# Product-key loop: low halves, one-hots, shift and gelu placed on other engines, with a semaphore for each step

### What does this kernel compute?

```python
def _L0_ffn_ref(inputs, gamma, beta, w_q, keys, key_in, key_out):   # h=8 heads, nk=64, k=8
    ...
    q = (xn @ w_q.T).reshape(b, n, 2, h, kd).transpose(2, 0, 1, 3, 4)
    sim = jnp.einsum('pbnhd,hkpd->pbnhk', q, keys)
    s, i = jax.lax.top_k(sim, k)
    ...
    all_scores = (sx[..., :, None] + sy[..., None, :]).reshape(b, n, h, k * k)
    all_idx = (ix[..., :, None] * nk + iy[..., None, :]).reshape(b, n, h, k * k)
    scores, pk = jax.lax.top_k(all_scores, k)
    idx = jnp.take_along_axis(all_idx, pk, axis=-1)
    w_down = key_in[idx]
    w_up = key_out[idx]
    o = jnp.einsum('bnd,bnhkd->bnhk', inputs, w_down)
    o = jax.nn.gelu(o, approximate=False) * jax.nn.softmax(scores, axis=-1)
    return jnp.einsum('bnhk,bnhkd->bnd', o, w_up)
```

### Which lines change?

- VectorE computes the low half of groups 1 to 5 and 7 of every tile as bank minus high half. Groups 0 and 6 stay with TensorE and ScalarE.
- The gelu is written back to its PSUM bank, and the product reads it there; the SBUF buffer G is left to the loading of the keys.
- The left one-hots are made in quarters (16 of 64 tokens of a half): three by VectorE, the last by GpSimd, with 16 operations of 128x128 and the indices as a scalar in each partition.
- The constant row that was added to the similarities by a matmul is copied into the PSUM bank by ScalarE ahead of them (seed).
- The indices are held once instead of twice in `cat`, and are turned by eight matmuls of 64 columns of weights instead of four of 128. The cast of the indices (topf) is done by ScalarE.
- VectorE's drains give way to a semaphore for every step, and the steps stand in another order. TensorE's turn and build stand ahead of the experts of their group.

The diff, cut to its core:

```diff
-        shift = c.sb("shift", [P, S], F16)
-        shift_rows = c.sb("shift_rows", [P, P], F16)
+        shift = c.sb("shift", [P, S])
...
-                        act.activation(shift_high[:, n * 512:(n + 1) * 512], psW[:, n, :], ACT.Copy, scale=KS)
-                        act.activation(shift_wide[:, n * 512:(n + 1) * 512], psW[:, n, :], ACT.Copy, scale=KS
-                                       ).then_inc(shift_copied, 1)
+                        act.activation(shift[:, n * 512:(n + 1) * 512], psW[:, n, :], ACT.Copy, scale=KS)
...
+                    def last_lefts(v):
+
+                        pool.wait_ge(catT_ready, v + 1)
+                        wait_count(pool, built, NB * v)
+                        for n in range(MQ):
+                            ins = pool.tensor_scalar(left[:, 1, HM - MQ + n, :], iota128[:], ixT[:, v % 2, n:n + 1],
+                                                     None, ALU.is_equal)
+                        ins.then_inc(last_left_ready, 1)
+
+                    for t in steps:
...
                     def subtract(t, g):
 
-                        if t == 0 and g == 0:
+                        if t == 0 and g == BY_TENSOR[0]:
                             pe.wait_ge(neg_ready, 1)
                         pe.wait_ge(high_ready, NG * t + g + 1)
                         pe.matmul(bank(t, g), neg_ident[:], GP[:, g % RING, 0, :], start=False, stop=True,
                                   skip_group_check=True).then_inc(rest_ready, 1)
...
-                    def build(u, q):
+                    def build(v, q):
 
                         h = q // (NB // 2)
-                        pe.wait_ge(factors_ready, 2 * u + h + 1)
-
-                        wait_count(pe, A_ready, NB * u + q)
+                        if q < NB - 1:
+                            pe.wait_ge(left_ready, (NB - 1) * v + q + 1)
...
-                    def similarities(u, s):
+                    def similarities(u, half):
 
                         pe.wait_ge(y_in[u % RT], 16 * (u // RT + 1))
-
-                        wait_count(pe, sim_copied, 2 * u + s)
-
-                        wait_count(pe, catT_ready, u - LEAD + 3)
-                        cols = slice(s * 512, (s + 1) * 512)
+                        pe.wait_ge(seed_ready, 2 * u + half + 1)
+                        cols = slice(half * 512, (half + 1) * 512)
                         for h in range(DH):
                             for n, (wp, yp) in enumerate(PASSES):
-                                pe.matmul(psS[:], yTp[:, u % RT, yp, h, :], wcp[:, wp, h, cols],
-                                          start=(h == 0 and n == 0), stop=False)
-                        pe.matmul(psS[:], shift_rows[:], shift[:, cols], start=False, stop=True).then_inc(sims_done, 1)
...
+                        pe.wait_ge(cat_ready, v + 1)
+                        wait_count(pe, catT_ready, v)
+
+                        pe.wait_ge(sim_copied, 2 * min(v + 2, NT))
                         for n in range(NC):
-                            mm = pe.transpose(psI[:, n * P:(n + 1) * P], cat[:, n, :, :].rearrange("p s n -> p (s n)"),
-                                              ident16[:])
+                            for s in range(2):
+                                mm = pe.matmul(psS[64 * s:64 * s + 64, n * P:(n + 1) * P], cat[:, n, :], ident16[:],
+                                               start=(n == 0), stop=True, skip_group_check=True)
                         mm.then_inc(cat_turned, 1)
...
-                    def step(t, i, k=None):
-                        k = t % 2 if k is None else k
+                    pe.matmul(psS[:], ident16[:], wcp[:, 0, 0, 0:512], start=True, stop=True).then_inc(bits_set, 1)
+                    for t in steps:
                         for g in range(NG):
-                            if has(t):
-                                experts(t, g, k, i)
                             if g == 1 and has(t + 2):
                                 turn(t + 2)
                             if g % 2 == 1 and has(t + 1):
                                 build(t + 1, g // 2)
+                            if has(t):
+                                experts(t, g)
                             if g >= LAG and has(t):
-                                combine(t, g - LAG, k)
+                                combine(t, g - LAG)
                             if g < LAG and has(t - 1):
-                                combine(t - 1, NG - LAG + g, 1 - k)
+                                combine(t - 1, NG - LAG + g)
                             if g in (3, 5) and has(t + LEAD):
                                 similarities(t + LEAD, g // 5)
-                            if has(before(t, g, 1)[0]):
-                                subtract(*before(t, g, 1))
-                    run(pe, step)
-                    subtract(NT - 1, NG - 1)
+                            if has(t) and g - 1 in BY_TENSOR:
+                                subtract(t, g - 1)
                     for g in range(NG - LAG, NG):
...
+                    def gelu(t, g):
+
+                        act.wait_ge(o_done, NG * t + g + 1)
+                        act.activation(bank(t, g), bank(t, g), ACT.Gelu, scale=1 / KS).then_inc(gelu_done, 1)
...
                     def low(t, g):
 
-                        act.wait_ge(rest_ready, NG * t + g + 1)
-                        act.activation(GP[:, g % RING, 1, :], bank(t, g), ACT.Copy).then_inc(parts_ready, 1)
-
...
+                    def copy_cat(v, s):
+
+                        rows = slice(64 * s, 64 * s + 64)
+                        src = psS[rows, :].rearrange("p (n s m) -> p n s m", n=NC, s=2)[:, :, s, :]
+                        if s == 0:
+                            act.wait_ge(cat_turned, v + 1)
+                            wait_count(act, right_ready, 2 * v - 2)
+                            wait_count(act, last_left_ready, v - 1)
+                        act.activation(ixT[rows, v % 2, :], src[:, 0, P // 2 - MQ:P // 2], ACT.Copy)
+                        ins = act.activation(catT[rows, v % 2, :, :, :],
+                                             src.unsqueeze(3).broadcast_to([64, NC, P // 2, RUN]), ACT.Copy)
+                        if s == 1:
+                            ins.then_inc(catT_ready, 1)
...
+                    def seed(u, half):
+
+                        if u == 0 and half == 0:
+                            act.wait_ge(bits_set, 1)
+
+                        wait_count(act, sim_copied, 2 * u + half)
+                        if half == 0:
+                            wait_count(act, catT_ready, u - 1)
+                        act.activation(psS[:], shift[:, half * 512:(half + 1) * 512], ACT.Copy).then_inc(seed_ready, 1)
...
+                    def index_values(u):
+
+                        act.wait_ge(found, 2 * u + 2)
+                        wait_count(act, chosen_ready, u)
+                        act.activation(topf[:].rearrange("p k r -> p r k"), topi[:], ACT.Copy).then_inc(topf_ready, 1)
...
-                    def product(t, g, k):
+                    def product(t, g):
 
                         dve.wait_ge(gelu_done, NG * t + g + 1)
                         if g == 0:
                             dve.wait_ge(A_ready, NB * t + NB)
-                        dve.tensor_tensor(bank(t, g), G[:, g % RING, :],
-                                          A[:, k, g * JG:(g + 1) * JG, :].rearrange("p j n -> p (j n)"),
+                        dve.tensor_tensor(bank(t, g), bank(t, g),
+                                          A[:, t % 2, g * JG:(g + 1) * JG, :].rearrange("p j n -> p (j n)"),
                                           ALU.mult).then_inc(prod_ready, 1)
 
-                    def factors(u, h, stage, k):
-
-                        ms = slice(h * HM, (h + 1) * HM)
-                        def cells(ap):
-                            return ap.rearrange("p m (c r) -> p m c r", r=RUN)
-                        def count(width):
-                            return (iota128[:, 0:width].rearrange("p (c r) -> p c r", r=RUN).unsqueeze(1)
-                                    .broadcast_to([P, HM, width // RUN, RUN]))
-                        def row(n, width):
-                            return catT[:, k, n, ms, :].unsqueeze(2).broadcast_to([P, HM, width // RUN, RUN])
-                        if stage == 0:
-
-                            dve.wait_ge(catT_ready, u + 1)
-                            wait_count(dve, built, NB * (u - 1) + (NB // 2) * (h + 1))
-                            dve.tensor_tensor(cells(left[:, h]), count(P), row(0, P), ALU.is_equal)
-                        elif stage == 1:
-                            dve.tensor_tensor(cells(right[:, h, 0]), count(NJ), row(1, NJ), ALU.is_equal)
-                        elif stage == 2:
-                            dve.drain()
-                            dve.tensor_tensor(cells(right[:, h, 1]), cells(right[:, h, 0]), row(3, NJ), ALU.mult)
+                    def low(t, g):
+
```

(190 more changed lines are left out.)

256 lines of the change are left out of this document (122 added, 134 removed).

### Where does the old version spend its time?

How to read it: one execution, slowest core, us unless ns; L and a number is a source line. 1 busy time by engine, 2 the same in 40 slices (tenths; PEclk the granted TensorE clock), 3 DMA queues, 4 the chain that set the end, 5 groups by cost and what they waited for, 6 DMA issues and landing times. The chain is left out here.

```text
span 2674.2 us, 76490 instructions; the slowest of 8 cores (2646.2 to 2674.2 us)
## 1 busy us (share of the span) xinstructions
PE 2348.7 (88%) x31464; PEld 1668.2 (62%) x31464; DVE 2088.0 (78%) x6698; ACT 1580.4 (59%) x2554; POOL 218.0 (8%) x196
## 2 busy tenths in 40 slices
PE   3489999999999999967999875899999989679996
PEld 3168888888888888823565552688888854333223
DVE  7798888888888888349698847888888636669875
ACT  4467777777777777644656432577777741026771
POOL 3300000000000000012243330000000000010000
PEclk7599999999999999976899975899999989879998
DMA  8301000000000000010000033000000010021101
GB/s 228 105 36 69 7 8 7 6 7 7 6 7 6 9 6 3 2 56 0 1 1 1 1 79 128 4 7 6 9 7 5 3 33 1 14 82 45 39 16 46
DMA packets 63724, 73.72 MB, mean 28 GB/s; under 512 B 30928, under 2 KB 55568, under 8 KB 61968
## 3 DMA queue, kind: packets, MB, share of 16 engines
q1 hardware_dynamic: 63376, 68.84, 8.6%
HBM read 49.64 MB, written 19.19 MB: 26 GB/s over the span
## 5 line engine op out<-in xcount | busy, mean ns | idle before, releaser
L593 PEld LDWEIGHTS peer0b_psO<-peer_yTp,peer_keyin 128*128 128x128 f16 x6144 | 366.0, 98 | 35.6
L593 PE MATMUL peer0b_psO<-peer_yTp,peer_keyin 128*128 128x128 f16 x6144 | 386.3, 220 | 0.0
L618 PE MATMUL peer0b_psX<-peer_keyout,peer0b_GP 128*128 128x256 f16 x3072 | 378.1, 273 | 0.0
L618 PEld LDWEIGHTS peer0b_psX<-peer_keyout,peer0b_GP 128*128 128x128 f16 x3072 | 285.0, 98 | 33.1
L769 DVE TENSOR_TENSOR peer0b_psO<-peer0b_G,peer0b_A 128x512 f32<-128x512 f32 x256 | 177.6, 694 | 119.0 <-ACT peer0b_G L720 118.9
L720 ACT ACTIVATE peer0b_G<-peer0b_psO 128x512 f32<-128x512 f32 x256 | 152.6, 596 | 136.2 <-PE peer0b_psO L593 135.9
L704 ACT ACTIVATE peer0b_GP<-peer0b_psO 128x512 f16<-128x512 f32 x256 | 153.2, 598 | 131.4 <-PE peer0b_psO L603 130.7
L593 PEld LDWEIGHTS peer1b_psO<-peer_yTp,peer_keyin 128*128 128x128 f16 x3072 | 184.5, 99 | 17.6 <-issue 0.9
L593 PE MATMUL peer1b_psO<-peer_yTp,peer_keyin 128*128 128x128 f16 x3072 | 194.8, 221 | 0.0
L618 PE MATMUL peer1b_psX<-peer_keyout,peer1b_GP 128*128 128x256 f16 x1536 | 189.4, 273 | 0.0
L2132 ACT ACTIVATE attb_pt<-attb_psE 128x512 f32<-128x512 f32 x256 | 139.0, 602 | 79.8 <-PE attb_psE L2076 79.2
(11 more groups left out here) (440 smaller groups left out, 4541.1 us busy)
## 6 DMA issues: line engine op xcount, KB each, us to landing
peer_yTp<-yT_scratch SPq DMA_DIRECT2D x48, 128.0 KB, 2.2
all_x<-in_x SPq DMA_DIRECT2D x4, 1024.0 KB, 12.3
peer0a_raw<-in_key_inT SPq DMA_DIRECT2D x16, 256.0 KB, 3.6
yT_scratch<-peer0a_yTh SPq DMA_DIRECT2D x16, 256.0 KB, 4.0
peer0b_G<-in_key_out SPq DMA_DIRECT2D x16, 256.0 KB, 3.2
keys_scratch<-peer_keyin SPq DMA_DIRECT2D x2, 2048.0 KB, 8.0
keys_scratch<-peer_keyout SPq DMA_DIRECT2D x2, 2048.0 KB, 8.4
peer_keyin<-keys_scratch SPq DMA_DIRECT2D x2, 2048.0 KB, 14.6
```

Of the source, the lines that this page charges most:

```text
L593: mm = pe.matmul(bank(t, g)[:, j * P:(j + 1) * P], keyin[:, kp, at:at + P], yTp[:, t % RT, yp, h, :], start=(j == 0 and h == 0 and n == 0) ...
L618: mm = pe.matmul(psX[:, k, 0:D], GP[:, g % RING, gp, j * P:(j + 1) * P], keyout[:, kp, jj * D:(jj + 1) * D], start=(jj == 0 and n == 0), s ...
```

### What were the times without the change?

| | |
|---|---|
| time, median of 3 runs | 2668.38 us (2655.31 to 2674.11) |
| the profiled execution's own time | 2676.19 us |
| its span on the slowest core | 2674.2 us |
| spans of the 8 cores | 2646.2 to 2674.2 us |
| TensorE (PE) busy | 2348.7 us, 88% of the span |
| VectorE (DVE) busy | 2088.0 us, 78% |
| ScalarE (ACT) busy | 1580.4 us, 59% |
| GpSimd (POOL) busy | 218.0 us, 8% |

### What happened to the run time?

Change in run time: -4.0%.

The changed kernel takes 2567.4 us (median of 10 runs; 2674.5 us before, also 10 runs). The ratio is 0.960, with a 95% interval of 0.957 to 0.963: it is 107 us faster, 4.0%.

The account below looks back on a forecast made before the run. TensorE was taken to bound the kernel before, VectorE after: 29.8 us of work plus 0.7 us of waits give a 30.5 us tile, 0.9 less; 48 tiles save 43 us: 2625 us, between 2588 and 2672 us 8 times in 10.

Parts of the forecast that it names:

- what bounded the kernel before: The loop before the change: TensorE bounds it, busy for 194.58 of 200 us, VectorE for 175.01, ScalarE for 144.73.
- the price of its matmuls: On TensorE: 0.21 us a subtraction, 0.22 a shift; six subtractions and two shifts go, 1.7 us a tile.
- the turn of the indices: On TensorE, once a tile: now eight matmuls, giving back about 0.2 us of the 1.7 us saved.
- the bound moves from TensorE to VectorE: In the loop after the change: VectorE needs 29.8 us a tile, TensorE 29.1, so VectorE becomes the bound.
- Two terms: In VectorE's sum: six low halves at 0.69 us each, 4.1 us more; the drains gone, with no figure given.
- Three smaller terms: In VectorE's tile: left one-hots from 4.57 to 3.43 us, copies in cat 0.5 us, product's read from PSUM 0.2 us.
- 0.7 us of waits on top of VectorE's work: VectorE's waits for the gelu, 2.7 us a tile before, remain where ScalarE switches tables: 0.7 us a tile.
- The way to the other side: GpSimd's one-hots slow VectorE, VectorE and TensorE wait once a tile: 1.5 us more, 32.0 us, 2697 us; slower over 1%: 0.11.

### Why was the prediction wrong?

**The cause.** The kernel is 107 us faster mainly because eight matmuls a tile left TensorE, the matrix engine, which was and stayed the bound of the loop: six that subtract the high half of a product and two that add a constant row, the shift. TensorE's work fell from 30.57 to 28.65 us a tile, 1.92 us, and the tile from 31.42 to 29.45 us, 1.97 us; over 48 tiles that would be 95 us, and the two loops measured 85 us less. Some 10 us more come off the start of the second call; the rest isn't taken apart. When five of the six subtractions were given back to TensorE, the kernel took 2626.2 us, 61 us more than with the whole change, although VectorE had 2.6 us a tile less to do.

**What made room for it.** VectorE could take the six low halves (the rest that f16 leaves of a product) only since its 17 drains a tile had gone. With a drain between two instructions the second started 0.09 us after the end of the first; without one, 0.08 us before it. With them put back, and all else of the change kept, the kernel took 2719.0 us, 154 us more than without and slower than before the change. The relief of TensorE is the gain; the semaphores in place of drains are its condition. Semaphores alone in the kernel before weren't tried. The kernel with five subtractions back is near to that, and what its loops keep of the gain, 18 us, is less than the three matmuls that it still lacks are worth, some 30 us; by this, which is an argument and not a run, the semaphores alone would bring nothing there.

**Right: what bounded the kernel before, and the price of its matmuls.** TensorE at 194.58 of 200 us was named, with 0.21 us for a subtraction, read as the time to the next start and not as its duration of 0.38 us. Five matmuls given back measured 1.06 us, 0.21 each. TensorE's work after was forecast as 29.1 us and measured as 28.65. 0.2 us of that was the turn of the indices, for which 0.2 us more was allowed: eight matmuls of half the columns hold TensorE 0.35 us (503.83 to 504.18 us), where four held it 0.32 (498.79 to 499.11 us). The other quarter of a microsecond isn't assigned.

**Wrong: "the bound moves from TensorE to VectorE".** This is the step that failed. VectorE was forecast at 29.8 us of work a tile, 2.3 more than before, and measured at 28.1, 0.6 to 0.8 more. What the sum left out is overlap. It added durations to a busy time, but neighbouring instructions of VectorE overlap, and busy time counts that once. The durations did grow, by 2.7 us a tile (30.9 to 33.7, from 300 to 900 us). The overlap grew too, by 1.9 us (3.6 to 5.5), and the prediction had that at nothing. Two terms hold it. The low half was priced by its duration, 0.69 us, where its follower starts 0.60 us after it: some 0.5 us for six. And the drains were taken as gaps only, while they also kept instructions from overlapping, inside the time that counts as busy: with the 17 put back the overlap fell from 5.5 to 4.0 us, 1.5 us. Together that is about 2 us, the growth that was measured. VectorE's 28.1 us stay under TensorE's 28.65, so the bound stays where it was.

Three smaller terms were off as well. The left one-hots (comparisons that mark an index in a row of 128) fell by 0.9 us a tile and not 1.1; the copies in cat, estimated at 0.5 us, gave 0.3 (their five groups took 1.4 us a tile, and then 1.1). The 0.2 us for the product's read from PSUM didn't come: 693 ns before, 695 after.

The Trainium skill, Perfetto Trace Analysis, Optimizing Scalar/DVE Operations, says that part of an instruction's profiled latency, the acknowledgement of its write, overlaps with the next instruction. The trace agrees: durations of 0.68 us, starts 0.60 us apart.

**Wrong: 0.7 us of waits on top of VectorE's work.** This step fell with the one before: the waits were added to the wrong engine. When VectorE's low halves were cut to an eighth of their width, TensorE's work stayed at 28.66 us and the tile fell to 28.94 us, with 0.3 us of idle time left. Of the 0.8 us that TensorE idles in the changed kernel, VectorE's lateness accounts for 0.5, nearly all of it at the turn of the indices. The tile is TensorE's work and its waits, 28.65 + 0.8 = 29.45 us, which is 95 us less over 48 tiles; the prediction had 43.

**The way to the other side, GpSimd slowing VectorE and TensorE waiting for VectorE once a tile.** The prediction named these two as what could make the kernel slower. Both are there, and small. With GpSimd's share of the one-hots given to VectorE, the product took 688 ns instead of 695, 1% less, and the kernel took 2565.0 us, the same as the changed one. The Trainium skill, Perfetto Trace Analysis, Optimizing Scalar/DVE Operations, says that the two share a read port of SBUF and that moving work between them might not help. Here the move didn't help, which agrees; as TensorE bounds the loop, the run doesn't show that the port is the reason. TensorE's wait at the turn is 0.8 us a tile, and took the place of one of 0.9 us that TensorE had before, for ScalarE's high half.

### What carries over to other kernels?

Price an instruction on a full engine by the distance to the next start, not by its duration, and look for two places of the trace that differ only in what stands between them. A drain's cost is partly hidden in busy time, so VectorE at 87% with 17 drains a tile had more room than the missing 13%. Add up the durations and subtract the busy time: the difference is the overlap, and it tells how much of it drains suppress. When work moves off the bounding engine, forecast the tile as that engine's remaining work plus its waits, and only then ask whether another engine's sum is truly larger.

### What did the runs show of the hardware?

- A drain between two instructions of VectorE moved the second start from 0.60 to 0.77 us after the first (128x512, f32 in PSUM to f16). With 17 of them a tile, instructions overlapped by 4.0 us a tile instead of 5.5.
- A wait of TensorE of 2.67 us was followed by a granted clock of 0.72 over 6 us, and by 24 matmuls in 2.74 us instead of 1.5. The clock was still 1.00 during the wait and 0.50 from 1.0 us after its end to 4.3 us after it, with TensorE at work again. Waits of 0.8 us at the same place in the changed kernel left the clock at 1.00. The longer wait cost its length and about 1.2 us more.
- A GpSimd comparison of 128x128 with a scalar per partition takes 0.82 us, so the 16 of a tile take 13 us; VectorE makes the same quarter in 1.21 us.
